# Two transformer layers on eight cores: the first group's keys loaded ahead of the second's, and the gaps of later groups cleared behind the first split

**Profiler page.** The page is one execution under the profiler, slowest core; times in us unless marked ns, Lnnn a source line. Parts: engine busy times, 40 slices in busy tenths (PEclk is TensorE's granted clock), DMA queues, the critical chain, the costliest instruction groups (busy, mean ns, idle before and its releaser), DMA issues.

```text
span 462.0 us, 9731 instructions; the slowest of 8 cores (452.3 to 462.0 us)
## 1 busy us (share of the span) xinstructions
PE 406.2 (88%) x3765; PEld 260.5 (56%) x3765; DVE 340.2 (74%) x641; ACT 272.7 (59%) x590; POOL 171.9 (37%) x295
## 2 busy tenths in 40 slices
PE   9798788959799972997496998999999999999895
PEld 9577667849799962786232443444343434363253
DVE  2377799998989731898386699998989999950313
ACT  1052657775687750374066377786868768758860
POOL 7050124423553540342720222692334131413770
PEclk9779999988899995599579799999999999999999
DMA  7801012413433699034138676251506000016011
GB/s 151 234 13 24 14 35 73 138 35 105 138 98 93 155 167 245 6 113 139 50 79 157 160 148 199 61 106 42 126 5 150 17 1 4 1 50 229 0 47 46
DMA packets 50318, 42.19 MB, mean 91 GB/s; under 512 B 10118, under 2 KB 42880, under 8 KB 50272
## 3 DMA queue, kind: packets, MB, share of 16 engines
q1 hardware_dynamic: 48420, 39.78, 33.5%
q10 hardware_dynamic: 1852, 1.80, 2.2%
HBM read 26.08 MB, written 15.01 MB: 89 GB/s over the span
## 4 chain that ended last, share of the span: by engine, by line
PE 37%; SPq 3%; DVE 3%; ACT 2%; POOL 2%; DMA 2%; issue 1%; ACTq 1%; POOLq 0%
PE t_y L2212 13%; PE t_r L2196 13%; PE t_a L188 6%; PE t_a L2176 3%; ACT t_prob L2259 2%; DVE t_mxc L212 2%; DMA t_k<-in_k_one 1%; SPq L118 1%; PE t_a L193 1%; PE t_r L2221 1%; POOL t_k L2374 1%; POOL t_q L2374 1%; ACTq L2278 1%; SPq L98 1%; DMA t_q<-t_mrows 0%
## 5 line engine op out<-in xcount | busy, mean ns | idle before, releaser
L2259 ACT ACTIVATE t_prob<-t_r 128x512 f32<-128x512 f32 (+2 forms) x320 | 152.0, 561 | 59.7 <-PE t_r L2196 59.2
L212 DVE TENSOR_REDUCE t_mxc<-t_a 128x2 f32<-128x1024 f32 (+3 forms) x133 | 149.0, 1158 | 25.7 <-PE t_a L193 23.1
L2196 PE MATMUL t_r<-t_q,t_k 122*128 122x128 bf16 (+1 forms) x576 | 90.8, 280 | 3.2 <-ACT t_prob L2259 2.6
L2212 PE MATMUL t_y<-t_prob,t_v 128*32 128x512 f32 (+3 forms) x768 | 77.9, 499 | 0.6 <-POOL t_prob L2396 0.5
L2396 POOL TENSOR_SCALAR_AFFINE_SELECT t_prob<-t_prob 128x512 f32<-128x512 f32 x64 | 40.2, 634 | 96.5 <-ACT t_prob L2259 96.5
L2196 PEld LDWEIGHTS t_r<-t_q,t_k 122*128 122x128 bf16 (+1 forms) x576 | 38.8, 99 | 54.2 <-ACT t_prob L2259 33.7
L188 PE MATMUL t_a<-t_k,t_q 51*128 51x128 bf16 (+3 forms) x504 | 51.9, 286 | 9.0 <-DMA t_k<-in_k_one 4.4
L188 PEld LDWEIGHTS t_a<-t_k,t_q 51*128 51x128 bf16 x504 | 19.7, 99 | 54.2 <-issue 28.1
L212 DVE TENSOR_REDUCE t_mxc<-f_c 128x2 f32<-128x1024 f32 (+3 forms) x19 | 21.5, 1163 | 14.6 <-PE f_c L193 14.3
L2212 PEld LDWEIGHTS t_y<-t_prob,t_v 128*32 128x32 f32 x768 | 17.6, 109 | 20.9 <-issue 12.5
L1675 POOL TENSOR_TENSOR f_mixs<-f_mix,f_mixs 128x512 fp32r<-128x512 f32 x16 | 21.0, 1321 | 20.8 <-ACT f_mixs L1210 17.3
(11 more groups left out here) (293 smaller groups left out, 839.8 us busy)
## 6 DMA issues: line engine op xcount, KB each, us to landing
scr_q<-f_part SPq DMA_DIRECT2D x16, 192.0 KB, 2.5
scr_k<-f_part SPq DMA_DIRECT2D x16, 192.0 KB, 2.6
t_q<-scr_q SPq DMA_DIRECT2D x14, 192.0 KB, 4.3
t_k<-scr_k SPq DMA_DIRECT2D x14, 192.0 KB, 4.8
t_q<-scr_q SPq DMA_DIRECT2D x42, 64.0 KB
t_k<-scr_k SPq DMA_DIRECT2D x42, 64.0 KB
scr_values<-f_v SPq DMA_DIRECT2D x8, 272.0 KB, 2.8
t_v<-scr_values SPq DMA_DIRECT2D x8, 272.0 KB, 5.3
```

The lines of the kernel that those rows point to most:

```text
L212: return V.tensor_reduce(out, data, AX.X, ALU.max, negate=True)
L2196: mm = pe.matmul(ring[n % RING_BANKS][:, at * w + lo:at * w + hi], k[z][0:depth, head, j * P:(j + 1) * P], q[z][0:depth, head, q0 + lo:q0 ...
L2212: mm = pe.matmul(ybank[32 * h:32 * h + 32, q0 - 512 * c:q0 - 512 * c + w], v[t % BUFS][:, (j * GH + h) * VW:(j * GH + h) * VW + 32], prob[ ...
L2259: nc.scalar.activation(prob[:, at % SLOTS, h0:h0 + m, 0:w], ring[n % RING_BANKS][:, 0:m * w].rearrange("p (h n) -> p h n", h=m), ACT.Exp). ...
```

**Old kernel.**

| | before |
|---|---|
| time, median of 3 | 465.29 us (465.09 to 466.88) |
| profiled execution | 463.79 us; span of its slowest core 462.0 us |
| spans of the 8 cores | 452.3 to 462.0 us |
| busy on the slowest core | TensorE 406.2, VectorE 340.2, ScalarE 272.7, GpSimd 171.9 us |
| one load of keys or queries (t_k, t_q from scratch) | 64.0 KB a piece, three pieces of q and three of k for each half of a group |
| one load of rest rows | 192.0 KB a piece, one of q and one of k for each half |

**Reference program.**

```python
def reference(x, ...):                    # x: (16, 1024, 256)
    xn = layernorm(x)
    x = x + attn0(xn, ...) + ffn0(xn, ...)      # attn0: three rounds, attention over the batch's first rows
    xn = layernorm(x)
    return x + attn1(xn, ...) + ffn1(xn, ...)

def attn1(x, q_w, q_b, kv_w, kv_b, o_w, o_b):   # 16 heads of 16, T = 1024
    q, k, v = heads(x @ q_w + q_b), *heads2(x @ kv_w + kv_b)
    att = q @ k.T * (1 / sqrt(16)) + alibi
    att = softmax(where(causal, att, -inf))
    return (att @ v) @ o_w + o_b

def ffn1(x, W_r, W_k, W_v, mu_r, mu_k):
    x_prev = shift_by_one_row(x)
    r = sigmoid((mu_r * x + (1 - mu_r) * x_prev) @ W_r.T)
    k = (mu_k * x + (1 - mu_k) * x_prev) @ W_k.T
    return r * (square(relu(k)) @ W_v.T)
```

**Change tried.** Each of the two loading queues (SyncE, ScalarE) takes one half of each group, instead of one group; in the planner, the keys of the second group come after those of the first, and the rest rows after all keys. Of the first group's keys SyncE loads half 0 and ScalarE half 1. The clearing of the third and fourth group's gaps moves behind the first group's split on GpSimd; the padding of v has its own semaphore. Costs, offsets (SKEW) and the hold of the planner have new values, which changes the order of the front on every engine. Cut (the table SKEW, and some costs, left out):

```diff
-HOLD = 0.14
+HOLD = 0.21
...
-                op("PE", 880 if full else 280, r + half, (kind + "p", it, half), *needs)
+                op("PE", (880 if kind == "qk" else 1150) if full else 280, r + half, (kind + "p", it, half), *needs)
...
-            op("SP", 1000, m(10 + n + 8 * b), ("mst", name, b), ("mlo", name), ("st", name, b))
+            op("SP", 1700, m(10 + n + 8 * b), ("mst", name, b), ("mlo", name), ("st", name, b), *([("keys", 0, 1)] if b else []))
+    stored = [("st", name, q) for name in "qk" for q in FIRST_BATCH] + [("mst", "q", 0), ("mst", "k", 0)]
     for t in range(EARLY):
         for e in range(2):
-            op(LOADER[t], 3300, 700 + 2 * t + e, ("keys", e, t), *[("st", name, q) for name in "qk" for q in FIRST_BATCH], ("mst", "q", 0), ("mst", "k", 0), tail=2200)
-            op(LOADER[t], 900, 710 + 2 * t + e, ("rests", e, t), *[("st", name, q) for name in "qk" for q in FIRST_BATCH], ("mst", "q", 0), ("mst", "k", 0), tail=2200)
+            op(LOADER[e], 3300, 700 + 2 * t + e, ("keys", e, t), *stored, *(("keys", e, u) for u in range(t)), tail=6000)
+            op(LOADER[e], 900, 710 + 2 * t + e, ("rests", e, t), *stored, *(("keys", e, u) for u in range(EARLY)), tail=2200)
...
                 if t == 0 and r == 0:
-                    pe.wait_ge(s_gap, 2 * (BUFS - EARLY) + 1)
+                    pe.wait_ge(s_pad, BUFS)
...
-            for n in range(EARLY, BUFS):
+            for n in range(BUFS):
+                pool.memset(v[n][:, QT * GH * VW:VPAD], 0.0).then_inc(s_pad, 1)
+
+            def gaps(n):
                 for at, op in enumerate((q[n], k[n])):
                     pool.memset(op[HALF // 2:HALF, :, :].bitcast(FP32), 0.0).then_inc(s_gap, 1)
                     pool.wait_ge(s_gap, 2 * (n - EARLY) + at + 1)
-            for n in range(BUFS):
-                filled = pool.memset(v[n][:, QT * GH * VW:VPAD], 0.0)
-            filled.then_inc(s_gap, 1)
...
                 elif what == "split":
                     split(t)
+                    if t == 0:
+                        pool.wait_ge(s_mp, SPLITS)
+                        for n in range(EARLY, BUFS):
+                            gaps(n)
```

More of the change, by code:

```diff
@@ L234 @@
 FRONT_TAIL = {"PE": 178, "ACT": 131, "DVE": 100, "POOL": 70, "SP": 2200}
-HOLD = 0.14
+HOLD = 0.21
 FILL, MAX_RANK = 0.6, 700
 PORT = {"root", "wide", "qbd", "pbd", "cur", "tsc", "mix", "ksl", "wlo", "pick", "mlow", "mlo", "mmix", "mmixl", "mksl", "brows"}
[L238 to L247, removed]
+SKEW = {"stats0": 847, "turn0": -344, "xTh": -2711, "xTl": 287, "f0": -4410, "bias": 1818, "x1": 1109, "stats1": -606,
+        "x1n": 1003, "turn1": -63, "x1h": -4680, "x1T": -3073, "gap": 2078, "vt": 1268, "lat": -1007, "latp": -1284,
+        "vst": 2304, "root": -301, "const": -389, "x1st": 1535, "sqr": 1624, "kv": 124, "gate": 1106, "marks": -405,
+        "again": 1966, "relu": 2648, "mix": -421, "var": -935, "re": 25, "ksl": -329, "x": 244, "mid": -1235,
+        "st": 2246, "vb": 1447, "mixh": 690, "mrows": -1730, "rests": -563, "k": -393, "q": -795, "kk": -1822,
+        "whi": 257, "r": 108, "mst": 119, "hi": -2619, "sqf": -3053, "more": 2221, "lo": -140, "brows": -1624,
+        "wsum": 347, "wcen": -1813, "sub2": 71, "sub1": -1252, "x1l": -1639, "keys": 1841, "qbd": -2751, "pbd": 508,
+        "mxp": -831, "mxr": 924, "dev1": -1051, "lora": 478, "dif": -1095, "wlo": -1552, "sq": 282, "small": -31,
+        "mixl": -951, "pvp": 473, "cen": -428, "qkp": -719, "ffn": 7, "fst": -368, "pick": -520, "xn": 222,
+        "v": 9, "dev0": 52}
 class FrontPlan:
@@ L400, in latent @@
         src = ("cur", n, 0) if it == 0 else ("lat", n, it - 1)
-        op("PE", 870 if w == W else 330, r, ("latp", n, it), src, ("bd", 0), ("cen", 1, it),
+        op("PE", 950 if w == W else 330, r, ("latp", n, it), src, ("bd", 0), ("cen", 1, it),
            *([("norm", 1, 0)] if n == 1 and it == 0 else [("eps", 1, it)] + last_of(("lat", 1, it)) * (n == 2) if it > 0 else []))
@@ L459, in front_steps @@
     op("POOL", 770, m(4), ("mrstd",), ("mstat",))
-    op("DVE", 400, m(5), ("mx1n",), ("mrstd",))
+    op("DVE", 800, m(5), ("mx1n",), ("mrstd",))
     op("PE", 200, m(6), ("mturn",), ("mx1n",))
@@ L465, in front_steps @@
     for n, name in enumerate("qk"):
-        op("PE", 800, m(10 + n), ("mp", name), ("mlow",), *weights)
+        op("PE", 1000, m(10 + n), ("mp", name), ("mlow",), *weights)
         op("ACT", 250, m(10 + n), ("mhi", name), ("mp", name))
-        op("DVE", 250, m(10 + n), ("mre", name), ("mhi", name))
+        op("DVE", 390, m(10 + n), ("mre", name), ("mhi", name))
         op("ACT", 250, m(10 + n), ("mmid", name), ("mre", name))
@@ L471, in front_steps @@
         for b in range(OWN):
-            op("SP", 1000, m(10 + n + 8 * b), ("mst", name, b), ("mlo", name), ("st", name, b))
+            op("SP", 1700, m(10 + n + 8 * b), ("mst", name, b), ("mlo", name), ("st", name, b), *([("keys", 0, 1)] if b else []))
+    stored = [("st", name, q) for name in "qk" for q in FIRST_BATCH] + [("mst", "q", 0), ("mst", "k", 0)]
     for t in range(EARLY):
         for e in range(2):
-            op(LOADER[t], 3300, 700 + 2 * t + e, ("keys", e, t), *[("st", name, q) for name in "qk" for q in FIRST_BATCH], ("mst", "q", 0), ("mst", "k", 0), tail=2200)
-            op(LOADER[t], 900, 710 + 2 * t + e, ("rests", e, t), *[("st", name, q) for name in "qk" for q in FIRST_BATCH], ("mst", "q", 0), ("mst", "k", 0), tail=2200)
+            op(LOADER[e], 3300, 700 + 2 * t + e, ("keys", e, t), *stored, *(("keys", e, u) for u in range(t)), tail=6000)
+            op(LOADER[e], 900, 710 + 2 * t + e, ("rests", e, t), *stored, *(("keys", e, u) for u in range(EARLY)), tail=2200)
         op("SP", 2800, 200, ("const", t), ("marks",), ("gap", 2 * t), ("gap", 2 * t + 1))
     op("SP", 1400, 205, ("const", 2), ("marks",))
-    op("PE", 800, m(20), ("mp", "v"), ("mlow",), ("mx1",))
+    op("PE", 1000, m(20), ("mp", "v"), ("mlow",), ("mx1",))
     op("DVE", 350, m(20), ("mvb",), ("mp", "v"))
-    op("DVE", 600, m(20), ("mmix",), ("mdif",))
+    op("DVE", 780, m(20), ("mmix",), ("mdif",))
     op("ACT", 400, m(20), ("mmixh",), ("mmix",))
     op("DVE", 300, m(20), ("mmixl",), ("mmixh",))
-    op("PE", 800, m(20), ("mp", "kk"), ("mmixl",))
-    op("PE", 800, m(20), ("mp", "r"), ("mmixl",), ("mre", "q"))
+    op("PE", 1000, m(20), ("mp", "kk"), ("mmixl",))
+    op("PE", 1000, m(20), ("mp", "r"), ("mmixl",), ("mre", "q"))
     op("ACT", 200, m(20), ("mrelu",), ("mp", "kk"))
@@ L489, in front_steps @@
     op("DVE", 200, m(20), ("mksl",), ("msqf",))
-    op("PE", 800, m(20), ("mp", "kv"), ("mksl",), ("mvb",))
+    op("PE", 1000, m(20), ("mp", "kv"), ("mksl",), ("mvb",))
     op("ACT", 300, m(20), ("mgate",), ("mp", "r"))
@@ L2034, in attend @@
         s_ow = sem("t_ow_parts")
-        s_gap = sem("t_gap_zero")
+        s_gap, s_pad = sem("t_gap_zero"), sem("t_pad_zero")
         s_const = [scr["t_s_const0"], sem("t_const_in")]
```

**Effect.** The kernel now needs 5.6% less time.

The changed kernel takes 439.03 us (median of 4 runs, 436.85 to 441.1) against 465.19 us for the kernel before (463.25 to 466.88): a ratio of 0.9438, 95% interval 0.9373 to 0.9504, so some 26 us less. The profiled execution has spans of 433.2 to 438.6 us; its slowest core is core 3, as before. Times into a span are compared from the first load on where that matters, since the stretch ahead of it moves by a few microseconds from run to run.

A forecast was written before the change was run, and what follows sets the result against it. The prediction took the kernel to be bound by a fixed order of work, TensorE waiting for the first group's keys. 12 + 1 + 7 = 20 us, less about 1 us: 465.3 - 19 = 446 us, 8 times in 10 between 439 and 457.

The forecast's parts named there:

- The wait for the first group's keys goes nearly whole, 12 us: Ahead of the first group's maxima, TensorE's 12.1 us wait for keys was to go nearly whole; counted as 12 us won.
- One microsecond from the half clock after the wait: Some 10 us after the wait, at granted clock 0.50, held up to 5 us more; 1 us counted, given VectorE's work.
- The new order may lose or win a microsecond or two: The front's newly planned order was to lose or win a microsecond or two; nothing counted in the sum.
- The clearing of the gaps moved behind the split, 7 us: GpSimd's 7.4 us of clearing four gaps ahead of the first split lay on the chain; 7 us counted as won.
- One microsecond lost to the delayed rest rows: Stores were to collide with the delayed rest rows; about 1 us taken off the gain.

**Why the prediction was right in direction and 7 us short.**

The kernel takes 439.0 us instead of 465.2. Three causes share the 26 us, told apart by adding them to the old kernel one after the other, each uncertain by 2 to 4 us: the new order of the loads, 9.6 us (alone it gave a ratio of 0.9793); the gaps of later buffers cleared by GpSimd behind the first group's split of the maxima instead of ahead of it, 7.1 us (0.9793 to 0.9641 when added, 6.1 us when undone in the changed kernel); the new order of the front's other work, together with the places of ScalarE's loads in it, 9.4 us (0.9641 to 0.9438).

- **The wait for the first group's keys goes nearly whole, 12 us.** The mechanism held: with loads in the new order the wait of 12.11 us is gone. The size was too large. With only the loads exchanged the first maxima moved by 8.5 us against the first load and the kernel by 9.6 us: TensorE was ready some 3 us later after the first load than before. ScalarE's issuing of keys in front of conversions is part of it (it idled 2.85 us there, and with ScalarE's later loads moved further back 1.3 us came back); the rest is not shown. What had delayed the keys was the rest rows ahead of them: with only the rest rows moved back, and both groups' keys still travelling at once, the kernel took 453.6 us, the same as with all loads reordered (455.8), and TensorE waited 0.52 us on the slowest core.
- **One microsecond from the half clock after the wait.** Within the front, the stretch behind the first maxima shrank by 1.6 us when only the loads changed (37.64 to 36.07 us on core 3; its granted clock rose from 0.82 to 0.94). That was about right for the slowest core; over the 8 cores the mean stayed at 36.3 us. VectorE is busy for 32.5 of those 36 us, which bounds what a faster TensorE can give back.
- **"The new order may lose or win a microsecond or two."** It stood in the sum with nothing, and this is the step that failed; it measured 9.4 us, the difference between changing loads and gaps alone (448.3 us) and the whole change. Two effects make it. Behind the first maxima the new order takes 31.7 us instead of 36.2 to 36.7, whether ScalarE's loads stand in a block or not: VectorE idles 1.1 to 1.7 us there instead of some 3.7 and has about 2 us less to do. From the first load to the first maxima it takes 10.6 us instead of 14.4, but only because ScalarE's loads are spread between its operations; with them in one block the changed kernel took 447.4 us, and its TensorE waited 5.59 us behind ScalarE's 9.35 us of issuing. Spreading them under the old order, where conversions already stood between them, gained nothing that shows (449.9 us against 448.3). So the two win together what neither wins alone. The old trace bore the hint: in the 60.5 us from the first load to the front's end VectorE was busy 39.7, so 20.7 us were idle and only 12 of them lay in the stall; after the change 6.0 us of idle time are left.
- **The clearing of the gaps moved behind the split, 7 us.** It measured 6.1 to 7.1 us, and the mechanism held: the 7.4 us of clearing left the chain. A part was not foreseen: 1.8 us came back, since TensorE turned the first group's maxima only after the second group's first maxima and filler matmuls.
- **One microsecond lost to the delayed rest rows.** It was not seen: TensorE waited 0.22 us before the first logits, for the spread rows of maxima and not for rest rows.

The sum of 446 lay 7 us above the time: it counted 3.4 us too much for the loads (13 against 9.6), nothing for the new order's 9.4, and 1 us for a loss that did not come. The time, 439.03, sits on the low edge of the range of 439 to 457, and that it still lies inside is luck in part, as the overcount on the loads covered a third of the two misses on the other side.

**What to carry to other kernels.**

When an engine waits for a load, look at what stands ahead of that load in the queue before looking at what travels beside it: here large loads that were needed last had been issued first. When a stall is taken out, sum the idle time of the engine that will bound next over the whole stretch, not only inside the stall; here VectorE had 20.7 us of it and the stall held 12. Loads issued by an engine that also computes belong between its operations at points where nobody waits for it: in one unbroken row they cost the changed kernel all that its new order had won. Two changes can each look worthless alone and still be worth 9 us together, so undo each one in the final kernel as well as adding it to the old.

**What the runs showed of the hardware that was not expected.**

Issuing is not cheap for the engine that issues. With ScalarE's 18 loads in one block, 1,560 KB in all, it stood 9.35 us without arithmetic, more than those bytes need at the 222 GB/s that the core moved in that stretch (7 us, an estimate). Most loads held it 0.3 to 0.6 us each; three pieces of 64 KB took 2.66 us where three otherwise took 1.28, and what held them is not shown. The Trainium skill, in "DMA: Bandwidth & Descriptors", section "Issuing engines are not separate DMA queues", says that starting DMAs from several engines only saves the time to initiate them, "which is usually small relative to the DMA itself". For one load that holds here, 0.3 to 0.6 us to issue rest rows against 5.6 to 6.3 us to their landing; for eighteen in a row on an engine that others wait for it was not small, and the measurement decides. The same section's statement that DMAs of all engines share 16 DMA engines and interleave fits the run in which both groups' keys travelled at once and TensorE waited 0.35 to 1.15 us for keys on three of the eight cores, but no run here separates it from other reasons.
